# Normalising that also carries batch 0's projection, zero stores and the choice of experts, with router logits in column groups and the residual rows kept in SBUF

**Profile.** The page is one execution under the profiler, slowest core; times in us unless marked ns, Lnnn a source line. Parts: engine busy times, 40 slices in busy tenths (PEclk is TensorE's granted clock), DMA queues, the critical chain, the costliest instruction groups (busy, mean ns, idle before and its releaser), DMA issues.

```text
span 2255.6 us, 46652 instructions
## 1 busy us (share of the span) xinstructions
PE 1902.3 (84%) x13780; PEld 1225.6 (54%) x13781; DVE 1608.0 (71%) x5834; ACT 892.8 (40%) x1939; POOL 731.3 (32%) x1044
## 2 busy tenths in 40 slices
PE   5722999999999999998999999999996788887666
PEld 5721555555555555555555555555553566665444
DVE  4559878878888788887888888788872233334666
ACT  1100344444444444444444454444443333342222
POOL 2220122322223322233222332223332444445664
PEclk9985999999999999999999999999999899999998
DMA  7644989888888888888889898898863544446887
GB/s 236 208 175 126 261 221 242 249 225 234 223 241 240 239 236 222 244 245 235 238 220 247 238 243 238 223 248 242 228 175 112 156 127 132 126 131 182 248 255 232
DMA packets 504958, 481.57 MB, mean 214 GB/s; under 512 B 42912, under 2 KB 474288, under 8 KB 504768
## 3 DMA queue, kind: packets, MB, share of 16 engines
q1 hardware_dynamic: 448640, 407.95, 64.3%
q0 software_dynamic: 28448, 44.76, 7.4%
q10 hardware_dynamic: 27680, 26.52, 3.8%
HBM read 278.64 MB, written 199.89 MB: 212 GB/s over the span
## 4 chain that ended last, share of the span: by engine, by line
PE 55%; DVE 19%; DMA 9%; issue 9%; POOL 3%; SPq 2%; ACT 1%; ACTq 1%; DVEq 0%; POOLq 0%
PE bank L755 9%; PE bank L781 7%; PE bank L727 7%; PE bank L888 6%; DVE dump L1282 5%; DMA xT<-xn_cols 4%; DMA opsq<-mrow 4%; PE bank L731 3%; PE bank L899 3%; DVE mrest L1281 3%; PE bank L804 2%; DVE x L1303 2%; DVE bias_sb L1294 2%; PE bank L813 2%; PE bank L730 2%
## 5 line engine op out<-in xcount | busy, mean ns | idle before, releaser
L1029 ACT ACTIVATE probs<-bank 128x512 f32<-128x512 f32 x1024 | 607.0, 596 | 787.1 <-PE bank L731 775.3
L1281 DVE TENSOR_REDUCE mrest<-bank 128x1 f32<-128x256 f32 x1024 | 430.7, 421 | 169.7 <-PE bank L755 126.8
L1282 DVE CUSTOM_DVE_ANT_0 dump<-bank,arena 128x256 bf16<-128x256 f32 x1024 | 424.2, 414 | 0.0
L755 PE MATMUL bank<-opsk,opsq 96*128 96x128 bf16 (+4 forms) x3072 | 369.8, 262 | 13.2 <-DVE mwin L1282 12.2
L727 PE MATMUL bank<-ident,arena 128*128 128x128 f32 x1536 | 352.0, 283 | 0.9 <-ACT probs L1029 0.9
L1294 DVE SCALAR_TENSOR_TENSOR bias_sb<-tri,bank 128x129 f32<-128x129 f32 x1024 | 286.1, 347 | 59.3 <-PE bank L770 58.0
L564 POOL TENSOR_TENSOR parts<-x,parts 128x512 bf16<-128x512 f32 x96 | 111.4, 1160 | 661.5 <-DVE parts L1305 661.1
L727 PEld LDWEIGHTS bank<-ident,arena 128*128 128x128 f32 x1536 | 192.6, 141 | 205.6 <-issue 110.5
L755 PEld LDWEIGHTS bank<-opsk,opsq 96*128 96x128 bf16 (+1 forms) x3072 | 194.9, 101 | 177.9 <-issue 112.2
L730 PE MATMUL bank<-opsq,opsk 98*128 98x64 bf16 (+3 forms) x1024 | 281.4, 275 | 0.0
L731 PE MATMUL bank<-opsq,opsk 98*128 98x448 bf16 (+3 forms) x1024 | 279.6, 273 | 0.0
(11 more groups left out here) (145 smaller groups left out, 2785.3 us busy)
## 6 DMA issues: line engine op xcount, KB each, us to landing
arena<-bias_rows SPq DMA_DIRECT2D x128, 768.0 KB, 9.0
bias_rows<-bias_sb SPq DMA_DIRECT2D x128, 516.0 KB
opsk<-qk_parts SPq DMA_DIRECT2D x128, 384.0 KB, 7.9
qk_parts<-parts SPq DMA_DIRECT2D x96, 384.0 KB
qk_parts<-parts SPq DMA_DIRECT2D x96, 256.0 KB
opsq<-qk_parts SPq DMA_DIRECT2D x64, 384.0 KB, 6.8
expert_out<-arena SPq DMA_DIRECT2D x144, 128.0 KB
arena<-bias_rows SPq DMA_DIRECT2D x256, 64.0 KB, 8.7
```

Of the source, the lines that this page charges most:

```text
L755: mm = pe.matmul(bank[to, c0:c0 + m], q[:, h, rows], k[:, X, h, j0:j0 + m], start=True, stop=True)
L1029: a.activation(probs[:, J % 2, h], ST[un % 2][:, :], ACT.Exp).then_inc(S("exp_done"), 1)
L1281: v.tensor_reduce(mrest[:, un:un + 1], FB[un % 3][:, EPITCH:L], AX.X, ALU.max)
L1282: v.tensor_tensor_reduce(dump[:, un % 2, 0:EPITCH], FB[un % 3][:, 0:EPITCH], win[:, s.p1q, window_at(un), 0:EPITCH], 1.0, -3.4028234663852 ...
```

**Old kernel.**

| | before |
|---|---|
| median of 3 runs (lowest to highest) | 2275.7 us (2272.14 to 2283.1) |
| the profiled execution: its time, its span | 2257.3 us, 2255.6 us |
| TensorE busy | 1902.3 us (84%) |
| VectorE busy | 1608.0 us (71%) |
| ScalarE busy | 892.8 us (40%) |
| GpSimd busy | 731.3 us (32%) |
| mean DMA rate | 214 GB/s |

**Task.**

```python
# x: (16, 512, 256) f32; 16 heads of 16; 16 experts of width 128, two chosen a row
xn  = layernorm(x)                                  # no scale, no shift
q, k, v = split(xn @ in_proj_weight.T + in_proj_bias)
q   = q / 4
rel = clip(j - i, -64, 64) + 64
att = softmax(q @ k.T + take(q @ rel_pe.T, rel)) @ v
s   = att @ out_w.T + out_b
r   = sigmoid(xn @ gate_w + gate_b)                 # 16 columns
val, ind = top_k(r, 2);  val = val / sum(val)
mlp(x, g, u, d) = (silu(x @ g) * (x @ u)) @ d
f   = xn + mlp(xn, shared) + sum_k val[k] * mlp(xn, experts[ind[k]])
out = x + s * silu(f)
```

**Change tried.** The normalising loop is unrolled and runs 16 + 8 rounds: in `after(n)` each engine also takes pieces of other work, the zero stores from round 2, the projection of batch 0 with its splits and stores in rounds 5 to 18, and the choice of experts in four chunks of four batches, each chunk in eight parts, two a round, from round 8 to 23. The router's matmuls have `gw_sb` (16 columns) stationary and the turned rows moving; the four tiles of a batch write rows 32 j of one bank, which is then copied by ScalarE and turned back in one transpose. The constant rows of `opsk` are written by a DMA, not by GpSimd, and `vals` is set by VectorE before the loop. A buffer `kept` of 16 batches holds `opsq`, `opsk` and `probs` until the attention is over, and from then on all rows of `x`, loaded one batch every eight expert blocks; the combining stage adds them from there. Its columns and attention rows are loaded into eight buffers, columns five tiles ahead. The core of the diff:

```diff
-        opsq = sb("opsq", [KMAX, NQ, QH, L], BF16)
-        opsk = sb("opsk", [KMAX, NQ, 2, QH, L], BF16)
-        probs = sb("probs", [P, 2, QH, L], F32)
+        kept = sb("kept", [P, NB, TB, D], F32)
+        kept_flat = kept[:].rearrange("p b j d -> p (b j d)")
+        opsq_n, opsk_n = NQ * QH * L // 2, NQ * QH * L
+        opsq = kept_flat[0:KMAX, 0:opsq_n].bitcast(BF16).rearrange("p (a h l) -> p a h l", a=NQ, h=QH)
+        opsk = kept_flat[0:KMAX, opsq_n:opsq_n + opsk_n].bitcast(BF16).rearrange("p (a k h l) -> p a k h l", a=NQ, k=2, h=QH)
+        probs_flat = kept_flat[:, opsq_n + opsk_n:]
+        probs = probs_flat.rearrange("p (a h l) -> p a h l", a=2, h=QH)
+        assert opsq_n + opsk_n + 2 * QH * L == NB * TB * D
+        columns_flat = sb("columns", [P, LS * D], F32)[:]
+        xT = columns_flat[:, 0:TB * D].rearrange("p (j k t) -> p j k t", j=TB, k=KT)
+        x32 = columns_flat[:, TB * D:TB * D + 2 * L].rearrange("p (a l) -> p a l", a=2)
+        assert TB * D + 2 * L == LS * D
...
-            for qd in range(NQ):
-                emit(Step(-1, qd, first=True))
+            if 0 in between:
+                between[0]()
+            for qd in range(1, NQ):
+                emit(Step(-1, qd, first=True, projected=True))
                 if qd in between:
                     between[qd]()
             for b in range(NB - 1):
...
+        AHEAD = (Step(-1, 0, first=True), Step(-1, 2, first=True))
+        AHEAD_XT_AT = 2
+        AHEAD_QK_AT = {5: (0, 0), 6: (0, 1), 10: (1, 0), 11: (1, 1)}
+        AHEAD_ITEM_AT = {6: (0, 0), 7: (0, 1), 9: (0, 2), 11: (1, 0), 12: (1, 1), 14: (1, 2)}
+        AHEAD_SPLIT_AT = {8: (0, 0), 9: (0, 1), 10: (0, 2), 13: (1, 0), 14: (1, 1), 16: (1, 2)}
+        AHEAD_V_AT = {15: 0, 16: 1, 17: 2, 18: 3}
+        AHEAD_V_OUT_AT = {16: 0, 17: 1, 18: 2}
+        CONST_AT = 1
+        ZERO_AT = 2
+        CHUNK = 4
+        LOGITS_LAG, EXP_LAG, CHOOSE_LAG = 3, CHUNK + 3, CHUNK + 4
+        assert NB >= 16 and NB % CHUNK == 0
+        def normalising(norm, after):
+            for n in range(NB + 2 * CHUNK):
+                if n < NB:
+                    norm(n, n % 2)
+                after(n)
...
+            def after(n):
+                if n == CONST_AT:
+                    sp.wait_ge(S("zeros_done"), 1)
+                    sp.dma_start(order_d.rearrange("(p b) c -> p (b c)", p=P), zeros[:, 0:NBLK].bitcast(U32)).then_inc(S("order_zeroed"), 16)
+                    sp.wait_ge(S("pool_const"), 8)
+                    sp.dma_start(opsk[KROWS:KMAX].rearrange("r a k h l -> r (a k h) l"),
+                                 minus_one[:].unsqueeze(1).to_broadcast([KMAX - KROWS, 2 * NQ * QH, L])).then_inc(S("minus_in"), 16)
+                    sp.wait_ge(S("rel_split"), 1)
+                    for part, (g0, step, cnt_) in K_PART_AT.items():
+                        for k in range(cnt_):
+                            g = g0 + k * step
+                            sp.dma_start(rel_ops[g * HD:(g + 1) * HD, :], relp[:, part, :]).then_inc(S("rel_in"), 16)
+                if 0 <= n - ZERO_AT < len(BIAS_RUNS):
+                    to, src = BIAS_RUNS[n - ZERO_AT]
+                    sp.dma_start(to, src).then_inc(S("bias_zeroed"), 16)
+                if n in AHEAD_SPLIT_AT:
+                    mt, c = AHEAD_SPLIT_AT[n]
+                    store_parts(AHEAD[mt], c)
+            assert ZERO_AT + len(BIAS_RUNS) <= NB
+            normalising(store_norm, after)
...
             def load_tile(n, u):
-                rows = rows_of(n)
-                q = S(f"tile_in{u}")
-                sp.dma_start(cx[:, u], x_flat[rows]).then_inc(q, 16)
-                sp.dma_start(cs[:, u], s_d[rows]).then_inc(q, 16)
-            for n in range(XS):
+                sp.dma_start(cs[:, u], s_d[rows_of(n)]).then_inc(S(f"tile_in{u}"), 16)
+            for n in range(LS):
                 load_tile(n, n)
 
-            def store_y(n, u, i):
+            def store_y(n, slot, i):
+                u = slot % XS
+                if slot == 0 and not isinstance(n, int):
+                    sp.dma_start(kept[:, bass.ds(i - 1, 1)].rearrange("p b j d -> p (b j) d"), x_rows[i - 1]).then_inc(S("x_kept"), 16)
                 sp.wait_ge(S("y_ev"), n + 1)
                 alone(sp)
                 sp.dma_start(eout_d[rows_of(n)], ysb[:, u]).then_inc(S(f"y_out{u}"), 16)
 
-            rounds(sp, NBLK, store_y)
-            def store_tile(n, u, i):
+            assert NBLK // (2 * XS) - 2 == NB
+            rounds(sp, NBLK, store_y, 2 * XS)
+            def store_tile(n, slot, i):
+                u = slot % XS
                 sp.wait_ge(S("out_done"), n + 1)
                 alone(sp)
                 sp.dma_start(out_flat[rows_of(n)], cout[:, u]).then_inc(S(f"out{u}"), 16)
-                if not isinstance(n, int) or n + XS < NT:
-                    load_tile(n + XS, u)
-            rounds(sp, NT, store_tile)
+                if not isinstance(n, int) or n + LS < NT:
+                    load_tile(n + LS, slot)
+            rounds(sp, NT, store_tile, LS)
...
                 g.tensor_tensor(rstd[:, u], rstd[:, u], minus_half[:], ALU.pow).then_inc(S("rstd_done"), 1)
-            pairs(pool, NB, norm)
-            pool.wait_ge(S("rstd_done"), NB)
-            g.memset(opsk[KROWS:KMAX], -1.0).then_inc(S("att_const"), 1)
-            pool.wait_ge(S("att_const"), 1)
-            g.memset(vals[:], 1.0).then_inc(S("att_const"), 1)
...
-            def router(n, u):
-                pe.wait_ge(S("xTn_done"), n + 1)
-                wait(pe, S("logits_done"), n - 1)
-                for j in range(TB):
-                    for k in range(KT):
-                        mm = pe.matmul(ps[4 + u][:, j * NE:(j + 1) * NE], xTn[:, u, j, k], gw_sb[:, k],
-                                       start=k == 0, stop=k == KT - 1)
-                mm.then_inc(S("logits_mm"), 1)
...
+            def router(n):
+                u = n % 2
+                pe.wait_ge(S("xTn_done"), n + 1)
+                wait(pe, S("router_T_done"), n)
+                for k in range(KT):
+                    for j in range(TB):
+                        mm = pe.matmul(ps[4][32 * j:32 * j + NE, 0:P], gw_sb[:, k], xTn[:, u, j, k],
+                                       start=k == 0, stop=k == KT - 1)
+                mm.then_inc(S("router_mm"), 1)
+            def turn_logits(n):
+                pe.wait_ge(S("router_T_done"), n + 1)
+                wait(pe, S("logits_done"), n)
+                pe.transpose(ps[5][:, 0:P], router_T[:, n % 2], ident[:]).then_inc(S("logits_turned"), 1)
+            def after(n):
+                if 0 <= n - 1 < NB:
+                    router(n - 1)
+                if 0 <= n - 2 < NB:
+                    turn_logits(n - 2)
+                if n in AHEAD_QK_AT:
+                    mt, j = AHEAD_QK_AT[n]
+                    project_qk(AHEAD[mt], j)
+                if n in AHEAD_V_AT:
+                    project_v(0, AHEAD_V_AT[n])
+            pe.wait_ge(S("ident_done"), 1)
+            pe.wait_ge(S("const_in"), 16 * 9)
+            pe.wait_ge(S("cleared"), 1)
+            normalising(norm, after)
...
+            def router_rows(n):
+                act.wait_ge(S("router_mm"), n + 1)
+                wait(act, S("logits_turned"), n - 1)
+                a.copy(router_T[:, n % 2], ps[4][:, 0:P]).then_inc(S("router_T_done"), 1)
+            def router_exp(c):
+                tiles = slice(c * CHUNK * TB, (c + 1) * CHUNK * TB)
+                act.wait_ge(S("logits_done"), CHUNK * (c + 1))
+                a.activation(g1[:, tiles], logits[:, tiles], ACT.Exp, scale=-1.0).then_inc(S("router_exp"), 1)
...
             def load_columns(n, slot):
-                wait(act, S("c_y_mm"), n - XS + 1)
+                wait(act, S("c_y_mm"), n - LS + 1)
                 act.dma_start(cxT[:, slot].rearrange("p k t -> p (k t)"), xT_d[n]).then_inc(S(f"cxT_in{slot}"), 16)
 
             def combine(n, slot, i):
                 u = slot % 2
+                ahead = LS - 3
                 if is_first(n):
-                    load_columns(0, 0)
-                    load_columns(1, 1)
-                if not (isinstance(n, int) and n + 2 >= NT):
-                    load_columns(n + 2, (slot + 2) % XS)
+                    for m in range(ahead):
+                        load_columns(m, m)
+                if not (isinstance(n, int) and n + ahead >= NT):
+                    load_columns(n + ahead, (slot + ahead) % LS)
                 gate_silu(n, u, "c_gu_mm", "c_")
...
+            def norm(n, u):
+                if n == 0:
+                    statistics(n)
+                if n + 1 < NB:
+                    statistics(n + 1)
+                choose_at(n, 0)
+                if n >= LOGITS_LAG:
+                    logits_out(n - LOGITS_LAG)
                 dve.wait_ge(S("rstd_done"), n + 1)
...
+            def choose(c, part):
+                n = CHUNK * TB
+                tiles = slice(c * n, (c + 1) * n)
```

(131 more changed lines are left out.)

198 lines of the change are left out of this document (78 added, 120 removed).

**Outcome.** The kernel now needs 3.5% less time.

| | before | after |
|---|---|---|
| median of 4 executions (lowest to highest) | 2276.18 us (2272.14 to 2283.1) | 2195.7 us (2195.36 to 2197.84) |
| ratio, 95% interval | | 0.9645 [0.9611, 0.968] |
| the profiled execution: time, span | 2257.3 us, 2255.6 us | 2195.46 us, 2193.7 us |

The change takes 80.5 us off the medians, but only 61.9 us lie between the two profiled spans: the profiled execution of the kernel before was 18.9 us under its own median. What goes with such a spread is taken up in the experiments and at the end.

A forecast was written before the change was run, and what follows sets the result against it. Serial phases before the row maxima, then column waits in the last stage, were taken as bounds, with traffic next in the loop and GpSimd in the last stage: 2276 - 53 - 3 - 18 = about 2202 us, range 2178 to 2228.

The forecast's parts named there:

- Work moved into the loop takes its time off the path: Before the first row maxima: zeros, projection and choice inside the normalising loop remove 53 us, all on the path, and 3 more.
- 124 us as 16 of start, 96 for the loop and 12 for the end of the choice of experts: Start of the bias work on VectorE: near 124 us instead of 177.1, with sixteen batches at 6 us each.
- A batch takes 6 us, bound by traffic: Normalising loop: 1.57 MB a batch, plus 0.5 MB of zeros in eight, need 5 to 6.7 us at about 315 GB/s.
- A half clock in a less busy loop would cost 20 to 30 us of the gain: Normalising loop: a half clock, were it less busy, would take only 20 to 30 us off the gain.
- The fill on GpSimd holds VectorE: End of normalising: the last normalisation takes 13.02 us while GpSimd fills a constant; the change drops that fill.
- The router's matmuls shrink at least to half: Normalising loop: 16 narrow matmuls holding TensorE 3.60 us a batch become 8 of the 1.8 us transposes' width, plus one turn.
- Combining gives 18 to 20 us, down to a pace of about 2.7 us a tile: Last stage: a tile falls from 3.03 us to near 2.7, and 64 tiles give back 18 to 20 us.
- two terms for GpSimd: Last stage: 1.91 us of gathers and 0.68 of issue gaps a tile make GpSimd the next bound, near 2.7 us.
- One transfer less and a longer lead: Last stage: one of six transfers a tile leaves and columns come five tiles ahead, against TensorE's 33 us of column waits.
- Attention is untouched: Attention, some 1,460 us: no change; strongest contrary case 5% slower, taking back 74 us to 2278 us; slower overall 0.01.

**Why the prediction held, and which of its steps missed.**

Forecast were 2202 us, 2178 to 2228, and faster with a chance of 0.96; measured were 2195.7 us. The main cause is the front, the part of the kernel up to the first scores of the attention: VectorE's first work on the position bias starts at 127.9 instead of 177.1 us, and with the front alone changed the kernel took 2217.56 us against 2266.36, a ratio of 0.9765 [0.9698, 0.9832]. The rest is the combining stage, 164.2 instead of 196.0 us; with that half alone the ratio was 0.9909 [0.9879, 0.9938].

That the sum came within 6.5 us is in part luck. It had 56 us from the front, 18 from the combining stage and nothing from the attention, 74 in all. The two profiles have 49.9, 31.8 and -17.5 us, 61.9 us between the two spans; the medians are 80.5 us apart, because the profiled execution of the kernel before was 18.9 us faster than its median. Step by step:

- **Work moved into the loop takes its time off the path: right.** The bias work was put near 124 us and began at 127.9, a gain of 49 us instead of 53; and 3 us more were expected by the first maxima and 5.4 came (222.8 to 168.2 us). But 4.7 of these were lost again, since the first maxima took 7.84 us instead of 2.02 to land in the operand; the first transposed scores gained 49.9 us, not 56.
- **124 us as 16 of start, 96 for the loop and 12 for the end of the choice of experts: near by two errors that cancel.** The normalising was over at 102.9 us, 9 us before the 112 of the forecast, and from there it took 25 us, not 12, to the bias work. VectorE was busy 20.78 us from 100 to 125 us, most of it with the last chunk of the choice and batch 0's operands.
- **A batch takes 6 us, bound by traffic: the pace right, its cause half right.** 13 batches ran in the 80 us from 20 to 100, 6.15 us each. The full rate was put at 315 GB/s, from a share of 0.70 at 223 GB/s; measured were 351 and 346 GB/s at 0.99 and 1.00. But from 60 to 100 us VectorE was busy 37.95 us for six batches, 6.3 us each: the prediction had given it 3.5 + 2 us a batch and did not call it a limit. With the zero stores moved behind the loop the normalising ended 4.9 us earlier, not the 12 us that their bytes take at 350 GB/s.
- **A half clock in a less busy loop would cost 20 to 30 us of the gain: it came and cost far less.** A mean of 0.75 and 0.63 was granted from 20 to 60 and from 60 to 100 us. The loop kept its 6 us a batch; TensorE was busy only 20.13 and 24.59 of 40 us even so.
- **The fill on GpSimd holds VectorE: right.** In the kernel before, one normalising instruction took 11.28 us where the median is 0.41, while GpSimd filled 2 x 16384 constants in 13.7 us. With only that fill replaced by a DMA the bias work began 9.2 us earlier. The Trainium skill, "GPSIMD Engine Reference", section "Specifications", states that GpSimd shares its SBUF interfaces with VectorE, with contention for VectorE instructions in a two-port mode or with two SBUF inputs. This trace agrees in that the long instruction ran beside the fill; which mode it was in no run here shows.
- **The router's matmuls shrink at least to half: right in direction, mis-sized.** They were put at about 1.8 us a batch. The group took 13.9 us of TensorE in all, 0.87 us a batch, against 3.60 before; the turn of the logits adds 0.4 us a batch. The Trainium skill, "TensorEngine Tiling (Array Packing)", section "When to Use Tiling", names this swap of stationary and streaming operand with column tiling, fourfold where the side is 32 (here it is 16); 3.60 to 0.87 us a batch agrees. What it brought to the time is small: with the old router in the new loop the bias work began at 134.7 us instead of 127.9 to 130.3.
- **Combining gives 18 to 20 us, down to a pace of about 2.7 us a tile: the term that was mis-sized.** It gave 31.8 us. The prediction's own two terms for GpSimd, 1.91 us of gathers and 0.68 of gaps a tile, make 2.59 us, not 2.7; measured were 112.9 / 56.5 = 2.00 and 34.4 / 56.5 = 0.61 us, and a pace of 164.2 / 63 = 2.61. The pace before was 196.0 / 63 = 3.11 us a tile over the whole stage, not the 3.03 of the window that was read. Even 64 tiles at 3.03 - 2.7 are 21 us, and 18 went into the sum. That GpSimd comes next fits the profile after, where it was busy or in gaps of its own for 140.9 of 154 us; no run changed the gathers. Some of the 3.11 us was clock: while TensorE waited for columns it was granted the lower level for 24 us of the stage, against 3 us after, and a shared matmul took 431 ns in the mean, against 379.
- **One transfer less and a longer lead, both named as causes: the lead is enough.** With the residual rows loaded in this stage again, eight tiles ahead, and columns five ahead, the stage took 163.4 us. With columns two ahead and no residual loads it took 178.8 us, and TensorE waited 65.3 us for columns, against 1.2 us. The dropped transfer could pay only while somebody waited for the landing; the 17.2 us between 196.0 and 178.8 come from it and the eight buffers together, and no run parts those two.
- **Attention is untouched: not settled, and more likely wrong by some 10 us.** It was 17.5 us longer in the profile after. For chance speaks that in the kernel before, with only the shared buffer put in and timed the same (ratio 1.0004 [0.9982, 1.0026]), one profiled attention took 1500.1 us, where two profiles of the kernel before had 1485.6 and 1486.8. For a cost speaks that with the combining half alone the whole gained 14 to 27 us where its stage gained over 31, and that the six profiles with that half all had attentions of 1492.4 to 1504.7 us. The clock says the same: the six executions with that half alone had a mean granted clock of 0.963 to 0.966 over the whole, nine of the kernel before 0.959 to 0.968, although the new stage itself had 3 us at the lower level and the old one 24 to 34. An estimate from these clocks: outside the combining stage the six spent some 160 us at the lower level, the nine some 140. The shared buffer alone does not bring this about; what in the change does stays open.

The step that failed most is thus the combining stage's term, 18 us where 31.8 came; the front's 56 were 49.9, and the attention's nothing may have been a loss of some 10 us.

**What to carry to other kernels.**

Where an engine waits for a load to land, issue the load earlier; once it is early another transfer a tile may cost nothing: here 163.4 against 164.2 us, at a DMA share of 0.97. Setup work strung one behind the other (stores of zeros, a first projection, a choice over all rows) gives its length back once it runs inside a loop that another engine bounds, until the engine that takes it fills up: here VectorE, 37.95 of 40 us busy in the loop's second half and 20.78 of 25 us behind it. Before moving work back out, look at who queues behind it: the zero stores behind the loop gave VectorE 4 us and held the operand of the bias work for as long. Where executions of one kernel spread by 20 us, compare stages in the trace, and a total only with its interval.

**What the runs showed of the hardware that was not expected.**

- A share of 0.70 at 223 GB/s did not scale to the full rate: the loop reached 351 GB/s at 0.99 over 40 us, and 392 GB/s at 1.07 from 40 to 60 us. With the zero stores moved out of the loop it had 318 GB/s at 0.96, nearer to the 223 at 0.70, so the zero stores are part of the difference.
- The clock granted to TensorE fell to a mean of 0.75 and 0.63 in the new loop, where it was busy 20.13 and 24.59 of 40 us, from 1.00 at 32.3 before. The time at the lower of the two levels, 1.2 GHz, cost little: the eight transposes of a batch stand a few times in the chain, at 1.98 us once where they took 1.11 us another time.
- The same kernel on the same chip took 2252.36 to 2274.91 us in nine executions, with granted clocks of 0.968 to 0.959: the fastest had the highest mean clock and the two slowest the lowest. Nine thousandths of 2260 us are, between a full and a half clock, about 41 us more at the lower level (an estimate from these two clocks), for 22.5 us more time. The kernel after took 2195.36 to 2197.84 us in four, and the one with the combining half alone 2242.86 to 2250.32 in six. The kernels with the old combining stage spread more (2203.53 to 2228.35 for the front half alone), and that stage itself took 196.0 to 201.8 us in five profiles, with 24 to 34 us at the lower level, the new one 162.6 to 164.2 in five, with 3 us. What makes the clock differ from one execution to the next was not tested.
